# Attention with transposes that lag the scores by two pairs of tiles in place of one, and queries masked on POOL ahead of a wait

## The chip, the cores and the metric

The kernel runs on one core of a Trainium2 chip. The metric is the device time of one execution in microseconds (us); the time given for a kernel is the median of its runs. A core has TensorE (PE), VectorE (DVE), ScalarE (ACT), GpSimd (POOL) and SyncE (SP, which issues the DMAs here). Each works through its own queue in order, and they wait for one another by semaphores.

## The reference

One block of a hybrid network on an input of 4 x 512 x 128: `x + attention(norm(x))`, then a routed feed-forward layer, a state-space layer and a second feed-forward layer, each added to its input. The change touches the attention alone. It has 16 heads of 8 dimensions over 512 positions:

```python
qx, kx, vx = (split_head(x @ W.T) for W in (Wq, Wk, Wv))
srel = srel_skew(jnp.einsum('bhnd,hmd->bhnm', qx, ex))
qk = (jnp.einsum('bhnd,bhmd->bhnm', qx, kx) + srel) * inv_dim
atten = jax.nn.softmax(qk - mask, axis=-1)          # causal mask
out = jnp.einsum('bhnm,bhmd->bhnd', atten, vx)
```

## The kernel before

The kernel has three stages: `project` (normalisation and the projections, which go to DRAM in parts), `attend` (this change) and `mix` (the rest). In the profile `attend` runs from about 54 to 370 us.

**Tiles.** A tile holds 32 query positions of all four batches, 128 rows in all. A head has 16 tiles (`TILES`); tile n sees (n + 1) x 32 keys, so the tiles of a head grow from 32 to 512 columns and the next head starts at 32 again. Four tiles make a row (`PER`); tiles in row t need t + 1 transposes of 128 x 128. Two heads make a pass (`HP`, `STEPS` = 32 tiles) and eight passes make the stage, written as a loop whose first `LAG` steps stand ahead of it.

**What happens to one tile m.** TensorE computes the scores (`scores`: L603 the relative term in float32, L609 the product with the keys in bfloat16 parts, L613 the causal mask, which is last and raises `s_ok`). VectorE takes the row maximum (L528, `max_ok`). ScalarE computes the exponential (L569, `p_ok`). TensorE transposes it (`turn`, L623, `tr_ok`) into one of two banks, and the copy out of the bank goes to VectorE for even tiles (L534) and ScalarE for odd tiles (L575), each raising its `ev`. When a row of four tiles is complete, TensorE multiplies by the values (`values`, L637: 8, 16, 24 or 32 matmuls for rows 0 to 3, `pv_ok`). Behind a head's last row VectorE copies the result out (L538), TensorE turns it (`turn_out`, L644) and VectorE divides (L543, L546).

**The order.** It is written out by hand: each engine runs `step(it, m)` for m = 0, 1, 2 and so on. TensorE issues the scores of tile m in each step. In odd steps it adds the values of tile m - `PV`, if that ends a row, then the transposes of tiles m - `TURN` - 1 and m - `TURN`, then a `turn_out` for m - `TURN_OUT`. VectorE issues the maximum of m and in odd steps the output copy, the copy of m - `TURN` - 1 and the division; ScalarE the exponential of m and in odd steps the copy of m - `TURN`. The numbers are shared by all engines. Four banks hold scores: the scores of m wait for the exponential of m - 4. Two banks hold transposes: those of m wait for the copy of m - 2. The values wait for the copies of the last two tiles of their row:

```python
for k in (m - 1, m):
    pe.wait_ge(ev[k % 2], it * STEPS // 2 + k // 2 + 1)
```

**POOL.** For the head of the next pass, POOL multiplies the queries by a mask in two parts (L501, the first quarter of the blocks and the rest, each when its DMA has landed) and copies the head's values (L506). `head(it, i)` does that; ahead of it POOL waits for the head's last scores (`s_ok`) and its last values product (`pv_ok`). The scores of the next pass wait for the masked queries (`qd_ok`); a whole other head lies between. SyncE loads the next queries and keys when the head's last scores are done (L212, L205, L473, L475).

Of the kernel before, what the change touches and what calls it, by code (L numbers as in the profile page):

```python
# [22 lines left out]
NT = N // P  # L23
# [10 lines left out]
HP = 2  # L34
# [77 lines left out]
def hybrid_kernel(nc, x, consts, wq, wk, wv, wp, bp, relx, w_in, conv_w, conv_rows, conv_b, dt_bias, a_log,  # L112
# [7 lines left out]
    with ctx:  # L120
        def sb(name, shape, dt=fp32):
            return ctx.enter_context(nc.sbuf_tensor(name, shape, dt))

        def sem(name):
            return ctx.enter_context(nc.semaphore(name))

        psum = ctx.enter_context(nc.psum_tensor("psum", [P, 8, 512], fp32))
        bank = [psum[:, i, :] for i in range(8)]


        cst = sb("cst", [P, C_W])
        ident = cst[:, C_ID:C_ID + P]
        eps = sb("eps", [P, 1])
        ones = sb("ones", [1, P])
        o_all = sb("o_all", [P, NB, NT, D])

        x_all = sb("x_all", [P, NB * NT, D])
        w = MixWeights(sb, head_sel, chunk_sel)
        w_ok = sem("weights_in")

        with ExitStack() as mem:
            a = AttentionBuffers(nc, sem, mem)
            v_all = a.v_all
            weights = w.loads(w_in, conv_w, conv_rows, conv_b, dt_bias, a_log, norm_w, norm_b, w_out, gate, expert, wp, bp)
            project(nc, sem, bank, x, consts, wq, wk, wv, cst, ident, eps, ones, x_all, weights, w_ok, relx, v_all, q_parts, k_parts, q_late, a)
            attend(nc, sem, bank, cst, ident, relx, v_all, o_all, q_parts, k_parts, q_late, a, x_all, w, w_ok)
        mix(nc, sem, psum, bank, cst, ident, eps, ones, o_all, x_all, w, w_ok, cum_parts, out)
# [262 lines left out]
def attend(nc, sem, bank, cst, ident, relx, v_all, o_all, q_parts, k_parts, q_late, a, x_all, w, w_ok):  # L410
# [8 lines left out]

    PASSES = H // HP  # L420
    STEPS = HP * TILES
    TURN, PV, TURN_OUT = 2, 4, 6
    LAG = TURN_OUT
    qp_h = q_parts.rearrange("s i (h d) j n -> h s i d j n", d=HD)
    kp_h = k_parts.rearrange("s h i d j n -> h s i d j n")
# [9 lines left out]
    pv_ok = sem("b_out")  # L435
# [42 lines left out]
    with nc.Block() as block:  # L478
        @block.sync
        def _(sp):  # L480

            for i in range(HP):
                if i:
                    for k in range(2):
                        load_queries(sp, q_late, a, i, i, k).then_inc(q_in[i][k], 16)
                load_parts(sp, i, i)
            with sp.Fori(0, PASSES - 1) as it:
                for i in range(HP):
                    sp.wait_ge(s_ok, it * STEPS + (i + 1) * TILES)
                    sp.wait_ge(ready[i], 16 * (LOADS - 1))  # L490
                    for k in range(2):
                        load_queries(sp, q_late, a, it * HP + HP + i, i, k).then_inc(q_in[i][k], 16)
                    load_relative(sp, relx, a, it * HP + HP + i, i).then_inc(ready[i], 16)
                    load_parts(sp, it * HP + HP + i, i)

        @block.gpsimd
        def _(pool):
            def head(it, i):
                for k, blocks in enumerate((slice(0, FIRST), slice(FIRST, N // QB))):
                    pool.wait_ge(q_in[i][k], it * 16 + 16)  # L500
                    nc.gpsimd.tensor_tensor(  # L501
                        qd[i][:, blocks, :].rearrange("p k (b a) -> p b k a", a=QB),
                        qr[i][:, :, :].rearrange("p b (k a) -> p b k a", a=QB)[:, :, blocks, :],
                        cst[:, C_QM:C_QM + QB].unsqueeze(1).unsqueeze(1).to_broadcast([P, NB, blocks.stop - blocks.start, QB]),
                        ALU.mult).then_inc(qd_ok, 1)
                nc.gpsimd.tensor_copy(vh[i][:, :, 0:HD], v_all[:, :, bass.ds((it * HP + i) * HD, HD)]).then_inc(vh_ok, 1)  # L506

            for i in range(HP):
                head(0, i)

            pool.wait_ge(w_ok, 16 * WEIGHTS)
            nc.gpsimd.tensor_tensor(x_all[:, :, :], x_all[:, :, :], w.bp[:, :].unsqueeze(1).to_broadcast([P, NB * NT, D]), ALU.add)
            with pool.Fori(1, PASSES) as it:
                for i in range(HP):
                    pool.wait_ge(s_ok, it * STEPS - (HP - 1 - i) * TILES)
                    pool.wait_ge(pv_ok, it * HP * NT - (HP - 1 - i) * NT)
                    head(it, i)

        @block.vector
        def _(dve):  # L520
# [1226 lines left out]
```

## Time and profile before

| | us |
|---|---|
| median of 3 runs (656.33 to 659.87) | 658.0 |
| the profiled execution | 663.95 |
| its span, first to last instruction | 662.1 |
| TensorE busy in the span | 564.5 |
| VectorE busy | 432.9 |
| ScalarE busy | 328.7 |
| POOL busy | 193.5 |

The mean granted TensorE clock was 0.929 of full speed. The profile is that of one execution; its span is nearly all of that execution's time, and it is a little above the median of the runs. Matmuls overlap in TensorE's pipeline and their ends are modelled, so the start of the next instruction says more than the end of the last.

### The profile page before, as it was taken

What the parts mean: (1) busy time and instruction counts of PE and PEld (TensorE: products, weight loads), DVE (VectorE), ACT (ScalarE), POOL (GpSimd) and SP (SyncE); (2) the same over time, 40 slices, a digit from 0 to 9 for tenths busy, and PEclk for the clock granted to TensorE, in tenths of its full rate; (3) what the DMA queues carried; (4) which work ended last, traced back from release to release, by engine and by line L of the source; (5) the groups of instructions that cost most, each with busy time, mean ns of one, the idle gap of its engine ahead of it and who ended that gap; (6) DMA issues with size and microseconds to landing.
All of it is one profiled execution on the core that took longest, in us unless ns stands there. A gap on an engine that the chain in (4) does not pass through costs nothing. (4 is left out here: it accounts for less than half of the span.)

```text
span 662.1 us, 21773 instructions
## 1 busy us (share of the span) xinstructions
PE 564.5 (85%) x8300; PEld 357.3 (54%) x8300; DVE 432.9 (65%) x1239; ACT 328.7 (50%) x691; POOL 193.5 (29%) x165
## 2 busy tenths in 40 slices
PE   3517899999999999999999686978969869779785
PEld 2304566666666666666666543545646436446562
DVE  6523556566665656666665458868976796869767
ACT  2423455555555555555555422567722515577423
POOL 4026202333321233331120423006832340048422
PEclk9867999999999999999999978799988896989969
DMA  8972432344443234444310430010000100000001
GB/s 205 266 226 82 109 79 85 80 116 116 110 104 82 79 88 116 116 109 104 90 47 2 135 105 1 0 25 15 3 1 1 35 2 0 17 21 3 2 0 33
DMA packets 40309, 46.56 MB, mean 70 GB/s; under 512 B 7104, under 2 KB 31936, under 8 KB 40256
## 3 DMA queue, kind: packets, MB, share of 16 engines
q1 hardware_dynamic: 40256, 45.85, 26.3%
q8 instruction: 33, 0.54, 0.3%
q14 instruction: 20, 0.16, 0.1%
HBM read 38.63 MB, written 7.21 MB: 69 GB/s over the span
## 5 line engine op out<-in xcount | busy, mean ns | idle before, releaser
L569 ACT ACTIVATE pr<-psum,negm 128x32 f32<-128x32 f32 (+15 forms) x256 | 121.9, 487 | 128.4 <-DVE negm L528 125.5
L603 PE MATMUL psum<-rel,qd 128*32 128x32 f32 (+15 forms) x2048 | 162.7, 403 | 19.3 <-DMA qs<-q_parts 19.3
L528 DVE TENSOR_REDUCE negm<-psum 128x1 f32<-128x32 f32 (+15 forms) x256 | 111.5, 441 | 92.0 <-PE psum L613 86.8
L501 POOL TENSOR_TENSOR qd<-qr,cst 128x512 f32<-128x512 f32 (+1 forms) x32 | 76.3, 2383 | 243.0 <-PE psum L637 182.4
L623 PE MATMUL psum<-cst,pr 128*128 128x128 f32 x640 | 98.4, 285 | 0.5 <-DVE pt L534 0.4
L623 PEld LDWEIGHTS psum<-cst,pr 128*128 128x128 f32 x640 | 67.8, 141 | 21.1 <-issue 12.7
L534 DVE COPY pt<-psum 128x128 f32<-128x128 f32 (+3 forms) x128 | 62.2, 486 | 23.5 <-PE psum L623 23.1
L609 PE MATMUL psum<-ks,qs 96*32 96x32 bf16 (+15 forms) x1024 | 77.1, 283 | 0.0
L575 ACT ACTIVATE pt<-psum 128x128 f32<-128x128 f32 (+3 forms) x128 | 55.5, 433 | 26.6 <-PE psum L623 25.6
L1473 PE MATMUL psum<-ex_sb,c_xnT 128*128 128x512 f32 x128 | 62.4, 638 | 2.7 <-DVE res L1017 2.6
L603 PEld LDWEIGHTS psum<-rel,qd 128*32 128x32 f32 x2048 | 40.6, 111 | 44.1 <-DMA qs<-q_parts 19.6
L1017 DVE SCALAR_TENSOR_TENSOR res<-psum,onehot,res 128x128 f32<-128x128 f32 x192 | 51.9, 344 | 10.0 <-PE psum L1473 6.3
L613 PE MATMUL psum<-mneg,msel 128*32 128x32 bf16 x1024 | 50.9, 180 | 0.0
L637 PE MATMUL psum<-pt,vh 128*32 128x128 f32 x1280 | 47.2, 274 | 4.1 <-issue 1.7
L613 PEld LDWEIGHTS psum<-mneg,msel 128*32 128x32 bf16 x1024 | 30.6, 100 | 32.0 <-issue 26.0
L609 PEld LDWEIGHTS psum<-ks,qs 96*32 96x32 bf16 x1024 | 30.2, 98 | 29.6 <-issue 22.4
L892 POOL TENSOR_TENSOR lm<-lm,gm 128x1024 f32<-128x1024 f32 x16 | 37.8, 2361 | 21.2 <-ACT lm L1359 13.0
L1473 PEld LDWEIGHTS psum<-ex_sb,c_xnT 128*128 128x128 f32 x128 | 25.4, 207 | 33.8 <-issue 24.5
L637 PEld LDWEIGHTS psum<-pt,vh 128*32 128x32 f32 x1280 | 31.7, 110 | 8.5 <-issue 5.1
L1284 ACT ACTIVATE weighed<-psum,onehot 128x128 f32<-128x128 f32 x64 | 17.4, 383 | 29.2 <-PE psum L1473 16.5
L1041 DVE SCALAR_TENSOR_TENSOR xbc<-psum,cw_sb,xbc 128x511 f32<-128x511 f32 (+2 forms) x36 | 26.7, 746 | 3.8 <-ACT xbc L1317 2.9
L883 POOL TENSOR_TENSOR c_turned<-xd,dec 128x256 f32<-128x256 f32 x16 | 10.1, 631 | 63.3 <-ACT dec L1350 63.3
(179 smaller groups left out, 784.2 us busy)
## 6 DMA issues: line engine op xcount, KB each, us to landing
qr<-q_late SPq DMA_DIRECT2D x16, 768.0 KB, 6.7
rel<-in_relx SPq DMA_DIRECT2D x16, 272.0 KB, 6.4
qr<-q_late SPq DMA_DIRECT2D x16, 256.0 KB, 4.0
q_parts<-qpt SPq DMA_DIRECT2D x12, 256.0 KB, 4.6
qs<-q_parts SPq DMA_DIRECT2D x16, 192.0 KB
cum_l<-in_head_sel SPq DMA_DIRECT2D x8, 384.0 KB, 7.4
qs<-q_parts SPq DMA_DIRECT2D x16, 128.0 KB
k_parts<-kpt SPq DMA_DIRECT2D x12, 128.0 KB, 5.0
```

The source lines that it names most:

```text
L501: nc.gpsimd.tensor_tensor(qd[i][:, blocks, :].rearrange("p k (b a) -> p b k a", a=QB), qr[i][:, :, :].rearrange("p b (k a) -> p b k a", a= ...
L528: nc.vector.tensor_reduce(negm[:, m % STEPS:m % STEPS + 1], s_bank[m % S_BANKS][:, 0:(n + 1) * TQ], AX.X, ALU.max, negate=True).then_inc(m ...
L534: nc.vector.tensor_copy(pt[t][:, :, r, :], t_bank[m % T_BANKS][:, 0:(t + 1) * P].rearrange("p (j m) -> p j m", m=P)).then_inc(ev[0], 1)
L569: nc.scalar.activation(pr[n][:, 0:(n + 1) * TQ], s_bank[m % S_BANKS][:, 0:(n + 1) * TQ], ACT.Exp, bias=negm[:, m % STEPS:m % STEPS + 1]).t ...
L575: nc.scalar.activation(pt[t][:, :, r, :], t_bank[m % T_BANKS][:, 0:(t + 1) * P].rearrange("p (j m) -> p j m", m=P), ACT.Copy).then_inc(ev[ ...
L603: nc.tensor.matmul(s[row:row + 32, 0:w], qd[i][:, first // QB, 32 * c:32 * c + 32], rel[i][:, N - first:N - first + w], start=True, stop=F ...
L609: nc.tensor.matmul(s[row:row + 32, 0:w], qs[i][:, c, 2 * first:2 * first + 2 * QB], ks[i][:, c, 0:w], start=False, stop=False, skip_group_ ...
L613: last = nc.tensor.matmul(s[32 * c:32 * c + 32, w - TQ:w], a.msel[:, 32 * c:32 * c + 32], a.mneg[:, :], start=False, stop=True, skip_group ...
L623: last = nc.tensor.transpose(t_bank[m % T_BANKS][:, j * P:(j + 1) * P], pr[n][:, j * P:(j + 1) * P], ident)
L637: last = nc.tensor.matmul(o_banks[i][VW * b:VW * b + VW, t * P:(t + 1) * P], vh[i][:, b * NT + j, :], keys[:, :, place(b), :], start=(j == ...
L1017: nc.vector.scalar_tensor_tensor(out=res[:, n, :], in0=bank[2 + u % EX_BANKS][:, e * D:(e + 1) * D], scalar=onehot[:, n, k * E // 2 + e:k ...
L1473: nc.tensor.matmul(bank[2 + u % EX_BANKS], tile(n), w.ex[:, 4 * k:4 * k + 4, :].rearrange("p e d -> p (e d)"), start=True, stop=True).then ...
```

## The change

The three lags that all engines share grow by two steps: the transposes and their copies run four and five tiles behind the scores (two and three before), the values products six (four), and the turn of a finished head eight (six). The loop's lead-in, `LAG`, follows. On POOL, the wait for the head's last values product moves from ahead of the two masks to ahead of the copy of the values.

```diff
-    TURN, PV, TURN_OUT = 2, 4, 6
+    TURN, PV, TURN_OUT = 4, 6, 8
...
-            def head(it, i):
+            def head(it, i, written=None):
                 for k, blocks in enumerate((slice(0, FIRST), slice(FIRST, N // QB))):
                     pool.wait_ge(q_in[i][k], it * 16 + 16)
...
                         ALU.mult).then_inc(qd_ok, 1)
+                if written is not None:
+                    pool.wait_ge(pv_ok, written)
                 nc.gpsimd.tensor_copy(vh[i][:, :, 0:HD], v_all[:, :, bass.ds((it * HP + i) * HD, HD)]).then_inc(vh_ok, 1)
...
                     pool.wait_ge(s_ok, it * STEPS - (HP - 1 - i) * TILES)
-                    pool.wait_ge(pv_ok, it * HP * NT - (HP - 1 - i) * NT)
-                    head(it, i)
+                    head(it, i, it * HP * NT - (HP - 1 - i) * NT)
```

## Rows read from the trace of the kernel before

**Rows 1.** The page: the span and TensorE's busy time, share, instructions.

```profile
span 662.1 us, 21773 instructions
...
PE 564.5 (85%) x8300; PEld 357.3 (54%) x8300; DVE 432.9 (65%) x1239; ACT 328.7 (50%) x691; POOL 193.5 (29%) x165
```

**Rows 2.** Waits, 54 to 375 us: engine, line, waited for, total us, times, longest.

```profile
PEld psum L637 <- issue: 5.1, 16, 1.9
...
PEld psum L623 <- ACT pr L569: 3.8, 17, 0.6
```

**Rows 3.** Windows: one head, busy us by engine, granted clock, DMA.

```profile
113.55:132.85 19.30, 19.20 (x382) 12.30 (x381) 11.97 (x31) 10.59 (x24) 5.02 (x3) 1.00 0.38 99
```

**Rows 4.** Timeline of TensorE around a head boundary: start us, us, line.

```profile
108.65 0.20 PE L613 MATMUL psum<-mneg,msel 128*32 128x32 bf16 x4
...
108.78 0.87 PE L623 MATMUL psum<-cst,pr 128*128 128x128 f32 x6
...
109.58 1.01 PE L603 MATMUL psum<-rel,qd 128*32 128x480 f32 x8
...
111.73 0.20 PE L613 MATMUL psum<-mneg,msel 128*32 128x32 bf16 x4
...
111.76 0.84 PE L637 MATMUL psum<-pt,vh 128*32 128x128 f32 x24
...
112.53 1.09 PE L623 MATMUL psum<-cst,pr 128*128 128x128 f32 x8
...
113.55 0.27 PE L603 MATMUL psum<-rel,qd 128*32 128x32 f32 x8
...
113.84 0.20 PE L613 MATMUL psum<-mneg,msel 128*32 128x32 bf16 x4
...
115.54 0.20 PE L613 MATMUL psum<-mneg,msel 128*32 128x32 bf16 x4
...
115.84 1.08 PE L637 MATMUL psum<-pt,vh 128*32 128x128 f32 x32
...
117.22 0.48 PE L603 MATMUL psum<-rel,qd 128*32 128x160 f32 x8
...
118.04 0.20 PE L613 MATMUL psum<-mneg,msel 128*32 128x32 bf16 x4
```

**Rows 5.** Timeline of VectorE and ScalarE around the same boundary.

```profile
106.23 0.58 ACT L569 ACTIVATE pr<-psum,negm 128x384 f32<-128x384 f32 x1 [0.32 <-DVE negm L528]
...
109.56 0.64 ACT L569 ACTIVATE pr<-psum,negm 128x448 f32<-128x448 f32 x1 [0.40 <-DVE negm L528]
...
110.10 0.48 ACT L575 ACTIVATE pt<-psum 128x384 f32<-128x384 f32 x1
...
111.99 0.69 DVE L528 TENSOR_REDUCE negm<-psum 128x1 f32<-128x512 f32 x1 [0.45 <-PE psum L613]
...
112.71 0.69 ACT L569 ACTIVATE pr<-psum,negm 128x512 f32<-128x512 f32 x1 [0.48 <-DVE negm L528]
...
115.10 0.60 ACT L575 ACTIVATE pt<-psum 128x512 f32<-128x512 f32 x1 [0.40 <-PE psum L623]
```

**Rows 6.** Timeline at the end of the stage.

```profile
362.62 0.20 PE L613 MATMUL psum<-mneg,msel 128*32 128x32 bf16 x4
...
366.05 0.60 ACT L575 ACTIVATE pt<-psum 128x512 f32<-128x512 f32 x1 [0.91 <-PE psum L623]
...
366.79 1.08 PE L637 MATMUL psum<-pt,vh 128*32 128x128 f32 x32 [0.78 <-ACT pt L575]
```

**Rows 7.** Timeline of POOL around the boundary of rows 4.

```profile
117.12 1.29 POOL L501 TENSOR_TENSOR qd<-qr,cst 128x512 f32<-128x512 f32 x1 [12.97 <-PE psum L637]
119.18 3.50 POOL L501 TENSOR_TENSOR qd<-qr,cst 128x1536 f32<-128x1536 f32 x1 [0.77 <-DMA qr<-q_late]
```

**Rows 8.** Windows: the stage's start and its end; columns as in rows 3.

```profile
54.00:60.00 6.00, 5.57 (x124) 3.82 (x128) 2.30 (x9) 2.48 (x8) 4.15 (x2) 0.56 0.22 82
...
366.00:370.00 4.00, 1.75 (x37) 1.26 (x36) 1.59 (x7) 0.60 (x1) 0.00 (x0) 1.00 0.00 0
```

## The prediction

> **What bounds the kernel now.** I read the page's busy times first: TensorE is busy for 85% of the span [rows 1]. I then asked for the waits in the attention stage alone. There TensorE hardly waits for anybody: the weight loads ahead of the values products (L637) stopped 16 times, for 5.1 us in all and 1.9 us at most, and those ahead of the transposes (L623) waited for an exponential for 3.8 us in 17 cases together [rows 2]. The windows confirm it: a head takes 19.30 us, TensorE is busy for 19.20 us of it, at a granted clock of 1.00 [rows 3]. So the order and the stops of TensorE's own queue set the length of this stage, and the other engines matter only where they make that queue stop. The transposes have next to nothing to gain from more lead.
>
> I write S, M, E, T, C for the scores, maximum, exponential, transposes and copy of one tile (0 to 15 in a head; even copies on VectorE, odd ones on ScalarE), and V2, V3 for the values products of the third and fourth row (tiles 8 to 11, 12 to 15). A pair is two tiles, and ScalarE's order in a pair is E, E, C.
>
> **The change part by part: where the order moves.** In each pair TensorE issues its two scores, a values product if one is due, then two tiles' transposes. Before, T10 and T11 run in the pair of S12 and S13, the long scores S14 and S15 follow, then V2. After, T10 and T11 run behind S14 and S15, then come S0 and S1 of the next head, the shortest of all, then V2. V2 needs C11, and ScalarE now issues C11 behind E15, where it was behind E13. V3 in turn moves from behind S2 and S3 to behind S4 and S5, which are longer. V0 and V1 fall behind S8 and S9, S12 and S13: long covers, no wait.
>
> **The new wait, V2 for C11.** I count from the start of S15's last matmuls, 111.73 us in the boundary shown. TensorE reaches V2 after 0.13 us of the usual gap ahead of transposes (108.65 to 108.78), 0.80 us for six transposes (108.78 to 109.58), 0.29 us for S0 and S1 (113.55 to 113.84) and 0.03 us (111.73 to 111.76): 1.25 us [rows 4]. C11 is ready later: M15 starts at 111.99, E15 at 112.71 and ends at 113.40, that is at 1.67 us. A copy begins up to 0.10 us ahead of the end of the exponential before it (E13 ends at 110.20, C11 starts at 110.10) and lasts 0.48 us [rows 5]. V starts 0.14 us behind the end of its last copy (366.65 to 366.79 in the drain) [rows 6]. So V2 starts at 1.67 - 0.10 + 0.48 + 0.14 = 2.19 us, and the queue stops for 2.19 - 1.25 = 0.94 us. Behind V2 stand T12 and T13 and the next head's S2 on: all of it moves. The bounds are 0.80 us (no delay behind the copy) and 1.04 us (no overlap on ScalarE).
>
> **The wait that goes, V3 for C15.** Before, V3 starts at 115.84, 0.30 us behind the start of S3's last matmuls, where V2 needs 0.03 us [rows 4]. C15 ends at 115.70 [rows 5], and 0.14 us behind that is 115.84: this is a wait of 0.27 us, and the waits list has such stops ahead of L637 at the head boundaries [rows 2]. After, S4 and S5 stand between T15 and V3. They cover 0.82 us (117.22 to 118.04 [rows 4]) and 0.03 us; C15, behind an E3 that is done by then, needs 0.10 us to start, 0.60 us (115.10 to 115.70) and 0.14 us, 0.84 us in all. That just fits, so 0.27 us is gained; it cannot be more, and if E3 is late it is less.
>
> Net per boundary 0.94 - 0.27 = 0.67 us, at 15 boundaries between 16 heads: 10.05 us.
>
> **The end of the stage.** The last head has no next scores to run. V2 would start at 362.62 [rows 6] + 2.19 = 364.81 and last 0.77 us (111.76 to 112.53 [rows 4]), so T12 starts at 365.58. Before, it starts 0.80 us behind the same mark (111.73 to 112.53 [rows 4]), at 363.42: 2.16 us later, and what follows (T14, V3, the last turn) keeps its order and its waits. But S15 comes 0.90 us earlier there, since T10 and T11 (0.80 us, and 0.10 us of gap) are still to come. Net 1.26 us. At the start of the stage the first transposes come a pair later, and the exponentials free the score banks in time: nothing.
>
> **The masks on POOL.** They may now start when the scores of the head are done and the queries have landed. In the boundary shown the first mask started at 117.12 behind V3, and the second, larger one waited 0.77 us for its DMA and ran from 119.18 to 122.68 [rows 7]. The DMA holds the second one as before, so the end of the two does not move; and the scores that need them begin at about 132.85 [rows 3], 10 us later. The edit is worth nothing because the whole other head hides it. Without it the masks would follow V3 at its new place, some 2.5 us later by the same additions, still hidden. Of the edited engines' queues, nothing else stands behind POOL's wait but the copy of the values, needed later than the masks. SyncE's loads wait for scores only and stay.
>
> **Sum.** 10.05 + 1.26 = 11.3 us. The profiled execution's span of 662.1 us would become 673.4 us. That execution took 663.95 us, 0.9% over the median of 658.0 us, so I add the 11.3 us to the median: 669.3 us, 1.7% slower.
>
> **Rivals.** (1) Not slower: the gap ahead of each group of transposes is itself a wait for a late exponential, and two pairs of lag remove it. It is 0.13 us where a values product shows 0.03 us [rows 4]; 0.10 us at 128 groups (8 pairs of 16 heads) would give back 12.8 us, and at every second of them 6.4 us. That makes 656.5 to 662.9 us. Against it: the transposes at 108.78 use E10 and E11, and E11 had ended at 106.81 [rows 5], 1.97 us before. It decides from 8 us given back on.
> (2) The first mask, now earlier, runs beside VectorE's copies and maxima around the boundary and holds them up. Its 1.29 us [rows 7] at 14 boundaries is at most 18 us: 687 us. Against it: both masks run beside VectorE's work already, and the waits list has no stop of TensorE that comes of it [rows 2].
> (3) The stops make the clock fall. In the stage's first 6 us the granted clock is 0.56 in the mean, mostly the lower of its two levels (1.2 GHz) [rows 8]; 0.44 of 6 us, 2.6 us, are lost in that. Once at each of 15 boundaries it would be 39 us more: 708 us. Against it: in the drain, with 1.75 us busy of 4, the clock stays at 1.00 (2.4 GHz) [rows 8]. The Trainium skill (TensorE: Matmul & The Clock Gate, "A second HAM failure mode: psum-queue depth-cycling") tells of a kernel whose short idle spells between groups of matmuls, bank after bank, let the clock go back and forth; by that rule this rival would hold. The heads of before, with a 0.27 us stop each, stay at 1.00 and don't bear it out [rows 3].
> That the change does not do what it says has its place in the forecast: each pair's second transposes still need the bank that the ScalarE copy behind the last two exponentials frees, so the lag buys no real lead.
>
> **How the numbers follow.** The likeliest case, 0.83, gives 669.3 us. Its own bounds: 15 times 0.53 to 0.77 us (0.80 and 1.04 us, less 0.27 us), with 1.1 to 1.4 us at the end, are 9 to 13 us; the stop of 1.9 us [rows 2] may come or go, and the runs shown spread by 2 us to each side: 664 to 674 us. Rival 1 has 0.09, rival 2 0.05, rival 3 0.03. To leave no more than 2 in 10 out I reach towards rivals 1 and 2: 661 to 676 us. About 0.5% (3.3 us) is what a measurement of this kernel tells from no change: slower 0.90 (the likeliest, rivals 2 and 3, less a small part of the likeliest's lower end), same 0.07 and faster 0.03 (rival 1).
>
> **What would show it.** In the profile after: a stop of about 0.9 us on TensorE ahead of the values product with 24 matmuls, released by ScalarE's copy, once a head; no stop ahead of the one with 32; a head of about 19.97 us; the first mask earlier, the second not; all heads at clock 1.00. I would be wrong if the product with 24 matmuls does not stop, if the gap ahead of transposes shrinks from 0.13 us, or if the second mask or the next head's first scores come late.

## The result and the profile after

The changed kernel takes 700.6 us (median of 4 runs, 697.29 to 704.57), the kernel before 658.9 us (4 runs, 656.33 to 660.99). The ratio is 1.064 with a 95% interval of 1.057 to 1.071: 41.7 us slower, where 11.3 us were forecast.

The page of the changed kernel: the span, the busy times, and the queue that fetches instructions (packets, MB, share).

```profile
span 695.5 us, 21745 instructions
...
PE 567.3 (82%) x8300; PEld 355.9 (51%) x8300; DVE 433.5 (62%) x1239; ACT 327.9 (47%) x691; POOL 193.2 (28%) x165
...
q8 instruction: 60, 0.98, 0.6%
```

The same queue on the page of the kernel before, a row that I had passed over:

```profile
q8 instruction: 33, 0.54, 0.3%
```

TensorE does the same work (564.5 us busy before [rows 1], 567.3 us after) in a longer time. The attention stage, from the first scores to the first instruction of the next stage, runs from 54.62 to 411.24 us, 356.6 us; before it was 54.43 to 370.47 us, 316.0 us. So 40.6 us are lost in there. The last stage, which no edit here touches, took 284.3 us in this profile and 291.6 us before; over the profiles of all runs below it took 284 to 296 us. Its spread is part of every total, so for gains of a few us the length of a head is the firmer reading.

Waits of the changed kernel in that stage (54 to 420 us), columns as in rows 2; lines stand one further down now (L604 for L603, L638 for L637).

```profile
PE psum L604 <- issue: 18.0, 13, 4.0
...
PE psum L638 <- ACT pt L576: 13.6, 17, 1.2
...
PEld psum L624 <- ACT pr L570: 3.2, 16, 0.2
...
PEld psum L638 <- issue: 0.8, 3, 0.3
```

Two rows stand out against [rows 2]. One is the wait of the values product for ScalarE's copy (once, for 0.8 us, before), which was forecast. The other, 13 stops ahead of scores that nothing in the profile releases ("issue"), up to 4.0 us long, was not. The transposes' waits for exponentials are what they were (3.2 us, 3.8 us before): the lag bought nothing there.

The forecast wait, in the timeline of a head boundary (the one that answers to rows 4 and 5):

```profile
131.95 0.20 PE L614 MATMUL psum<-mneg,msel 128*32 128x32 bf16 x4
...
132.08 0.88 PE L624 MATMUL psum<-cst,pr 128*128 128x128 f32 x6
...
132.88 0.27 PE L604 MATMUL psum<-rel,qd 128*32 128x32 f32 x8
...
132.93 0.69 ACT L570 ACTIVATE pr<-psum,negm 128x512 f32<-128x512 f32 x1 [0.48 <-DVE negm L529]
...
133.17 0.20 PE L614 MATMUL psum<-mneg,msel 128*32 128x32 bf16 x4
...
133.52 0.48 ACT L576 ACTIVATE pt<-psum 128x384 f32<-128x384 f32 x1
...
134.15 0.86 PE L638 MATMUL psum<-pt,vh 128*32 128x128 f32 x24 [0.78 <-ACT pt L576]
...
138.48 0.20 PE L614 MATMUL psum<-mneg,msel 128*32 128x32 bf16 x4
...
138.51 1.08 PE L638 MATMUL psum<-pt,vh 128*32 128x128 f32 x32
```

From the mark (131.95) V2 starts 2.20 us later, behind E15 (to 133.62) and C11 (133.52 to 134.00); 2.19 us were forecast. Against the 1.25 us at which TensorE would have been there this is a delay of 0.95 us; the row's 0.78 us counts from the modelled end of the matmuls ahead. V3 follows the last scores by 0.03 us, as forecast: its wait is gone. This head lasts 20.00 us (112.88 to 132.88), against 19.30 us in [rows 3].

POOL in the same stretch:

```profile
136.37 1.28 POOL L501 TENSOR_TENSOR qd<-qr,cst 128x512 f32<-128x512 f32 x1 [12.76 <-DMA qr<-q_late]
139.96 3.47 POOL L501 TENSOR_TENSOR qd<-qr,cst 128x1536 f32<-128x1536 f32 x1 [2.31 <-DMA qr<-q_late]
```

The first mask now starts ahead of V3, when its DMA lands, and the second waits longer for its own DMA than in [rows 7].

The stops that were not forecast, in the timeline of TensorE:

```profile
141.38 0.60 PE L645 MATMUL psum<-cst,ot 128*128 128x128 f32 x4
145.39 0.69 PE L604 MATMUL psum<-rel,qd 128*32 128x288 f32 x8 [3.41 <-issue]
...
148.77 0.75 PE L604 MATMUL psum<-rel,qd 128*32 128x320 f32 x2 [1.90 <-issue]
...
236.13 1.19 PE L604 MATMUL psum<-rel,qd 128*32 128x288 f32 x8 [4.01 <-issue]
```

The scores of 288 columns are tile 8 of a head. With a lead-in of eight steps this is where the loop's body begins: the three long stops (3.40 to 4.01 us) stand where TensorE jumps back. They come at every second jump. The shorter stops stand elsewhere: those of 0.30 to 1.90 us behind a long one are in the body's second tile (the row with 320 columns), four of 0.65 to 1.14 us are in the last tile of the body, and three of 0.16 to 0.45 us at tile 8 of the body's other head. After 4.01 us of stop the same matmuls take 1.19 us in place of 0.69 us. The windows show the clock (columns as in rows 3):

```profile
120.00:140.00 20.00, 19.22 (x384) 12.29 (x387) 11.97 (x31) 10.58 (x25) 4.93 (x4) 1.00 0.36 94
140.00:160.00 20.00, 14.69 (x196) 7.34 (x199) 7.55 (x20) 5.87 (x13) 3.66 (x2) 0.83 0.09 30
...
320.00:340.00 20.00, 16.03 (x226) 8.10 (x218) 8.22 (x21) 6.67 (x14) 3.09 (x2) 0.83 0.08 27
```

In the head with V2's stop alone the granted clock stays at 1.00; in the two windows with a long stop at the jump back, the back edge, its mean falls to 0.83. The heads with the three long stops have 0.88, 0.88 and 0.87 over 28.31, 27.65 and 27.28 us: by an estimate from these, some 10 us are lost to the lower clock, beside 18.0 us of stops.

So 60 instruction packets stand against 33, and the long stops lie at the loop's back edge. The theory that I took to the chip: TensorE's loop now lies at a place in its code where part of it has to be fetched again in each pass (the code theory). The rival: the longer lags themselves stop TensorE there (the order theory). The change moves the code: the lead-in holds the scores of eight tiles in place of six, and a tile's scores are 16 matmuls and 16 weight loads (x8, x4 and x4 in the timeline), so the loop starts 64 instructions later.

The trace also says when the packets came. The kernel before fetches none from 102 to 331 us, which is nearly all of its loop behind the first pass. The changed kernel fetches nine in each of three windows, 140 to 189, 231 to 279 and 320 to 370 us:

```profile
q8 instruction: 9, 0.15, 1.5%
...
q8 instruction: 9, 0.15, 1.5%
...
q8 instruction: 9, 0.15, 1.4%
```

These are the three passes that begin with a long stop; between them, and from 100 to 140 us, there is no packet. Three times nine are the whole difference between 60 and 33. So the code is fetched again in every second pass here, and not in each as the theory had it.

### The profile page after: what moved, and what is told of

It reads as the page before. It is cut to its first block and busy times, and to the rows that moved or that the text cites. A ratio compares the mean times of both kernels' runs of the same rounds, so it can differ in the third digit from the quotient of the medians.

```text
span 695.5 us, 21745 instructions
## 1 busy us (share of the span) xinstructions
PE 567.3 (82%) x8300; PEld 355.9 (51%) x8300; DVE 433.5 (62%) x1239; ACT 327.9 (47%) x691; POOL 193.2 (28%) x165
## 5 line engine op out<-in xcount | busy, mean ns | idle before, releaser
L604 PE MATMUL psum<-rel,qd 128*32 128x32 f32 (+15 forms) x2048 | 173.0, 409 | 38.2 <-DMA qs<-q_parts 20.2
L610 PE MATMUL psum<-ks,qs 96*32 96x32 bf16 (+15 forms) x1024 | 82.7, 287 | 0.0
L604 PEld LDWEIGHTS psum<-rel,qd 128*32 128x32 f32 x2048 | 42.7, 112 | 64.4 <-issue 34.5
L638 PE MATMUL psum<-pt,vh 128*32 128x128 f32 x1280 | 51.8, 277 | 13.6 <-ACT pt L576 13.6
L1474 PE MATMUL psum<-ex_sb,c_xnT 128*128 128x512 f32 x128 | 60.1, 619 | 3.3 <-DVE res L1018 3.3
L614 PE MATMUL psum<-mneg,msel 128*32 128x32 bf16 x1024 | 54.3, 182 | 0.0
L614 PEld LDWEIGHTS psum<-mneg,msel 128*32 128x32 bf16 x1024 | 32.6, 101 | 33.0 <-issue 26.8
L610 PEld LDWEIGHTS psum<-ks,qs 96*32 96x32 bf16 x1024 | 31.8, 99 | 33.8 <-issue 28.7
L638 PEld LDWEIGHTS psum<-pt,vh 128*32 128x32 f32 x1280 | 33.8, 110 | 17.8 <-DVE pt L535 15.2
```

Of the source, the lines that this page charges most:

```text
L604: nc.tensor.matmul(s[row:row + 32, 0:w], qd[i][:, first // QB, 32 * c:32 * c + 32], rel[i][:, N - first:N - first + w], start=True, stop=F ...
L610: nc.tensor.matmul(s[row:row + 32, 0:w], qs[i][:, c, 2 * first:2 * first + 2 * QB], ks[i][:, c, 0:w], start=False, stop=False, skip_group_ ...
L614: last = nc.tensor.matmul(s[32 * c:32 * c + 32, w - TQ:w], a.msel[:, 32 * c:32 * c + 32], a.mneg[:, :], start=False, stop=True, skip_group ...
L638: last = nc.tensor.matmul(o_banks[i][VW * b:VW * b + VW, t * P:(t + 1) * P], vh[i][:, b * NT + j, :], keys[:, :, place(b), :], start=(j == ...
L1474: nc.tensor.matmul(bank[2 + u % EX_BANKS], tile(n), w.ex[:, 4 * k:4 * k + 4, :].rearrange("p e d -> p (e d)"), start=True, stop=True).then ...
```

## The experiments

Added instructions are waits on a semaphore that has long been raised, two waits to an instruction, ahead of TensorE's first step of the stage. Every time stands beside the kernel before on the same chip.

**1. The changed kernel with 96 more instructions.**

```diff
+            for _ in range(192):
+                pe.wait_ge(w_ok, 16)
             steps(pe, step)
```

> The changed kernel with 96 more instructions on TensorE ahead of the attention loop: 192 waits on a semaphore that is long satisfied, two to an instruction, issued while TensorE waits for its first loads. The code theory (the 18 us of stops put down to issue, and the low clock behind them, come of where TensorE's loop body lies in its instruction memory, and the body is fetched again on each pass) expects the stops to go, the instruction queue to fall from 60 packets to some 33, and 670 us (658.9 plus the 11.3 us of the forecast). The order theory (the longer lags themselves stop TensorE at the loop's back edge) expects 700 us and 60 packets.

Measured: 682.8 us against 660.9 us, ratio 1.034 (1.027 to 1.041), 33 packets, none of them from 106 to 330 us, and no stop at the back edge.

```profile
215.63 0.27 PE L604 MATMUL psum<-rel,qd 128*32 128x32 f32 x8
216.89 0.86 PE L638 MATMUL psum<-pt,vh 128*32 128x128 f32 x24 [0.78 <-ACT pt L576]
235.63 0.27 PE L604 MATMUL psum<-rel,qd 128*32 128x32 f32 x8
```

Every later head is 20.00 us (215.63 to 235.63), V2's stop among it. The order theory falls. The time is still 13 us above the 670 us expected. The stage is 331.9 us here (52.80 to 384.74), 15.9 us more than before. Its first loop pass, where the code comes in for the first time, had two stops in place of one (2.38 and 2.00 us; a packet starts some 2.6 us ahead of the end of each), and its two heads are 6.7 us over 20.00 us each, where they were 1.9 us over 19.30 us: 4.8 us of the 15.9 us. What is left for the order is 11.1 us; 11.3 us were forecast. The remaining 6 us lie outside the stage or in the spread: the last stage, which the edit does not touch, took 295.0 us in this run's profile and 291.6 us before.

**2. and 3. The kernel before with 64 and with 192 more instructions** (the same edit, with 128 and 384 waits).

> The kernel before with 64 more instructions on TensorE ahead of its loop, so that the loop starts as many instructions into the code as in the changed kernel. The code theory expects some 50 to 60 instruction packets, stops of 1 to 5 us at the loop's back edge and about 688 us (658.9 plus 29). The order theory, and the theory that the change's lost time is all waits between engines, expect 659 us and 33 packets.

> The kernel before with 192 more instructions at the same place. If where the loop lies counts, and not how much code there is, this one is good again: 659 us and some 33 to 35 packets. If any added code costs, it is at least as slow as with 64: 688 us or more.

Measured: with 64, 706.0 us (ratio 1.066, 1.056 to 1.075), more than the changed kernel itself and 18 us more than expected; with 192, 664.4 us (1.007, 1.003 to 1.011) and 32 packets. The page and the waits of the run with 64:

```profile
q8 instruction: 69, 1.13, 0.7%
...
PE psum L603 <- issue: 29.3, 13, 5.5
```

The same work in the same order stops 13 times, and the stage is 44.1 us longer. The four long stops (4.55 to 5.48 us) now stand ahead of tile 6, where this loop begins, and each opens a pass with nine packets: 36 in all, the difference between 69 and 33. More code is not the cause, for 192 is good again. Its 3.5 us fit the added waits: the first scores came 7.3 us later (61.77 us in place of 54.43 us), and the stage was 2.5 us shorter, as its first pass ran without a stop.

**4. The mask part alone** (lags 2, 4 and 6).

```diff
-                    pool.wait_ge(pv_ok, it * HP * NT - (HP - 1 - i) * NT)
-                    head(it, i)
+                    head(it, i, it * HP * NT - (HP - 1 - i) * NT)
```

> The kernel before with the POOL edit alone: the lags stay 2, 4 and 6. The forecast's step says that a whole other head hides the masks: 659 us within 0.5%. The rival, that the earlier mask holds VectorE up, expects up to 18 us more, 677 us.

Measured: 658.9 us against 660.9 us, ratio 0.999 (0.994 to 1.004); heads of 19.30 us. The POOL part is worth nothing, and the rival about VectorE falls.

**5. The values products later still.**

```diff
-    TURN, PV, TURN_OUT = 2, 4, 6
+    TURN, PV, TURN_OUT = 4, 8, 10
```

> The changed kernel's transposes (four and five tiles behind the scores) with the values products eight tiles behind and the turn of a head ten, POOL as before, and 22 more instructions on TensorE ahead of its loop, so that the loop starts at the same place in the code as in the run with 96. V2 then has S0 and S1, T12 and T13, S2 and S3 between itself and T11. The wait theory (V2 waits for a copy that stands behind E15) expects no stop ahead of either values product, a head of 19.0 us in place of 20.0 us, and some 15 us less than the run with 96: 667 us. If the lag of the transposes itself costs time, a head stays at 19.7 us or more and the time near 680 us.

Measured: 655.0 us against 662.4 us, ratio 0.993 (0.989 to 0.997), 33 packets. A head takes 19.01 us:

```profile
208.35 0.27 PE L603 MATMUL psum<-rel,qd 128*32 128x32 f32 x8
...
227.36 0.27 PE L603 MATMUL psum<-rel,qd 128*32 128x32 f32 x8
```

Transposes that lag by two pairs cost nothing by themselves. Only V2's place behind the two shortest scores did. The time is below the 667 us expected: that was 15 us off run 1, whose first pass stopped longer, and whose last stage took 295.0 us in its profile against 284.1 us here.

**6. The copy ahead of the second exponential** (ScalarE alone, in the kernel of run 1).

```diff
+                if m % 2 and due(it, m - TURN):
+                    turned_copy(it, m - TURN)
                 if due(it, m):
                     probabilities(it, m)
-                if m % 2 and due(it, m - TURN):
-                    turned_copy(it, m - TURN)
```

> The changed kernel with 96 more instructions on TensorE, and on ScalarE the copy of a pair ahead of the second exponential of that pair in place of behind it. TensorE's order is untouched. The wait theory expects the stop ahead of V2 to shrink from 0.94 us to about 0.3 us (T11 ends 0.93 us behind the mark, the copy takes 0.48 us and the product follows 0.14 us later, 1.57 us, and TensorE is there at 1.25 us), a head of 19.4 us and 673 us. If C11 behind E15 is not the cause, the head stays at 20.0 us and the time at 683 us.

Measured: 668.2 us against 662.4 us, ratio 1.011 (1.002 to 1.019); 14.6 us less than run 1, on another chip. The head is 19.48 us and the stop ahead of V2 0.26 us:

```profile
208.90 0.27 PE L604 MATMUL psum<-rel,qd 128*32 128x32 f32 x8
209.64 0.86 PE L638 MATMUL psum<-pt,vh 128*32 128x128 f32 x24 [0.26 <-ACT pt L576]
228.38 0.27 PE L604 MATMUL psum<-rel,qd 128*32 128x32 f32 x8
```

TensorE's order and code are those of run 1, so C11's place behind E15 is what made V2 wait. The stage is 12.1 us shorter than in run 1: 7 us are 14 heads of 0.52 us less, and most of the rest is the second stop in the first pass, which does not occur here.

**7. and 8. Values later with the transposes as before, and the kernel before at the same place in the code.** The added instructions are 118 and 192; 60 of each stand in the stage before, where TensorE waits for its weights.

```diff
-    TURN, PV, TURN_OUT = 2, 4, 6
+    TURN, PV, TURN_OUT = 2, 6, 8
```

> The lags 2, 6 and 8: transposes as before, values products two tiles later, with 118 more instructions on TensorE ahead of the loop so that it starts where the loop of the good run with 192 does. 60 of them stand in the stage before, where TensorE waits for its weights. The wait theory expects V3's wait of 0.27 us to go and no new one: a head of 19.03 us, 4 us less than the kernel before, 655 us. The code theory expects 32 or 33 instruction packets. If one of them is wrong it is no faster than 659 us.

> The kernel before with 192 more instructions ahead of TensorE's loop, 60 of them in the stage before, so that the first scores are not late for them. The code theory expects 32 or 33 instruction packets, no stop in the first pass either and 657 to 659 us: it is what the run with lags 2, 6 and 8 is to be held against.

Measured against 662.4 us: 652.9 us, ratio 0.990 (0.986 to 0.995), and 656.9 us, ratio 0.997 (0.993 to 1.001); 32 packets each. Run 7 is the fastest of those repeated, 1.0% below the kernel before. Its heads:

```profile
208.71 0.27 PE L605 MATMUL psum<-rel,qd 128*32 128x32 f32 x8
...
227.74 0.27 PE L605 MATMUL psum<-rel,qd 128*32 128x32 f32 x8
```

19.03 us against 19.30 us: V3's wait of 0.27 us is gone, which is 4 us at 15 boundaries. As much stands between the medians of runs 7 and 8 (652.9 and 656.9 us), but that it is the same 4 us is not shown: in the two profiled executions the stage took 313.8 and 313.3 us, since run 7 stopped for 1.74 us in its first pass and run 8 did not.

**9. The same lags with nothing added.**

> The lags 2, 6 and 8 without any instructions added. The longer lead-in puts the loop 74 instructions further into the code than before, next to its place in the changed kernel (64 further). The code theory expects it in the bad region: 55 to 70 instruction packets, stops at the back edge, and about 690 us (658.9 less 4, plus 29 to 44), though the order of the work is the best of all runs. If the order alone decides, 655 us.

Measured: 693.2 us (median of 4: 701.40, 703.30, 684.95 and 651.51) against 662.9 us; 60 packets in the profiled execution of 701.4 us, three times nine of them in three passes of the loop as in the changed kernel, and the stage is 44.7 us longer than in run 7. The best order of all is a loss where the code lies badly. With so wide a scatter the ratio has no interval; why one execution took 651.5 us at the same place is open. The place alone does not settle it: at a bad place three passes of this execution and four of run 2 fetched again, and no profile shows the passes of the execution of 651.5 us.

**10. to 12. Where the bad region lies** (one execution each, the kernel before with 64, 256 and 640 waits).

> The kernel before with 32 more instructions ahead of TensorE's loop, half way to the run with 64. One look at the instruction packets: 33 if the bad region begins behind this place, 55 to 70 if it begins ahead of it; a step between the two and not a slope is what the code theory expects.

> The kernel before with 128 more instructions ahead of TensorE's loop. The region that is bad with 64 and good with 192 ends on one side of this place or the other: 33 packets or 55 to 70, nothing between. The run with 96 in the changed kernel starts its loop 32 later and is good.

> The kernel before with 320 more instructions, 256 more than the bad run with 64. If the place counts by the position in a packet of 256 instructions, this one is bad again: 55 to 70 packets and stops at each back edge. If the loop has only to lie far enough into the code, it is good like the run with 192: 33 packets. The first scores come some 25 us late in any case, for the added instructions outlast the loads, so its total time is not to be compared.

With 32: 33 packets, 662.0 us. With 128: 32 packets, 654.4 us. With 320, 70 packets and 731.2 us, the stops included:

```profile
q8 instruction: 70, 1.15, 0.7%
...
PE psum L603 <- issue: 72.8, 13, 41.3
```

41.3 us of that is the run through the added waits ahead of the first scores; the other 12 stops, 31.5 us, are like those of the run with 64, and the stage is 49.9 us longer than before. Ordered by how far the loop's start is moved against the kernel before (the longer lead-ins themselves move it by 64 in the changed kernel, 74 in run 9 and 138 in run 5):

| moved by | run | packets |
|---|---|---|
| 0 | before, 4 | 33 |
| 32 | 10 | 33 |
| 64 | changed kernel, 2 | 60, 69 |
| 74 | 9 | 60 |
| 128 | 11 | 32 |
| 160 | 1, 5, 6 | 33 |
| 192 | 3, 7, 8 | 32 |
| 320 | 12 | 70 |

The bad region lies between 32 and 128, and it is back 256 instructions further on. In the profiles of all good places no packet comes from 106 to 330 us. 0.54 MB in 33 packets are 16 KB each.

## Why the prediction was wrong, point by point

**What bounds the kernel: right.** TensorE's own queue set the stage, and the transposes gained nothing from more lead (3.2 us of waits after, 3.8 us before).

**The wait of V2: right.** V2 starts 2.20 us behind the mark, 2.19 us forecast, in the last head too (401.20 to 403.40 us), and run 6 shows its cause.

**V3's wait that goes: right.** 0.03 us behind S5's last matmuls, and heads of 19.03 us in run 7.

**Net per boundary, and the end: right in size.** 20.00 - 19.30 = 0.70 us a head (0.67 us forecast) and 11.1 us for all of the order in run 1 (11.3 us forecast). In run 1 the first head is 2.4 us shorter than before and the stretch behind the last head's start 3.7 us longer: net 1.3 us, 1.26 us forecast.

**The masks: right.** Run 4 is level with before, ratio 0.999.

**The failed step** is the last sentence of the end of the stage: "At the start of the stage the first transposes come a pair later, and the exponentials free the score banks in time: nothing." Two more steps of lead-in are 64 more instructions ahead of TensorE's loop, and they were not nothing. The sum lacked a term for where the loop lies. Two of the prediction's own signs fail with it: only three of the 14 heads between the first and the last take 20.00 us, and not all heads have clock 1.00. From the changed kernel's timeline the 14 heads between the first and the last take 311.4 us (70.78 to 382.14), 31.4 us over 14 times 20.00 us; the first pass had 1.9 us of that before too. That leaves 29.4 us for code fetched again in three passes and the clock behind it, and with the 11.1 us that run 1 shows for the order it makes up the 40.6 us of the stage within a tenth. The prediction did have the trace of it in hand: it let "the stop of 1.9 us" come or go without asking what an issue stop is, and the queue of instruction packets stood on the page. That stop ends at 81.47 us, and a packet starts between 78 and 79 us.

The Trainium skill (Runtime: NRT & Kernel Launch, "Instruction fetch mechanics") says that code comes in blocks of 16 KiB or 256 instructions, that TensorE's instruction memory is 128 KiB, and that a taken branch to a block outside the window has to fetch it before it goes on. The packets of 16 KB and the period of 256 agree. By an estimate from that page's eight blocks, a loop of some 1,610 instructions (1,520 matmuls and weight loads, the rest waits and counters), 6.3 blocks, lies across seven blocks from most starting places and across eight from some 75 of every 256. The bad region found, at least 10 wide and narrower than 96, is in keeping with that, but how many packets TensorE holds, why nine come in a pass, and why not in every pass, was not measured. The page's window of two pages differs from the run: at a good place the loop of more than six blocks runs behind its first pass without a packet (none from 102 to 331 us in the kernel before), and the measurement decides.

**Rivals.** (1) The gap ahead of transposes did not shrink: 0.13 us (131.95 to 132.08), as before. (2) Fell with run 4. (3) The clock did not fall for V2's stop, 1.00 in the heads of 20.00 us; it fell for the long stops at the back edge, which the rival did not name. Its 708 us are nearer to the result than the forecast, by another mechanism.

**The range and the chances.** 661 to 676 us was built from the costs of the order alone. Slower had 0.90; the sign was right, the size off by almost four times.

## What to carry to other kernels

When an edit lengthens or shortens the code ahead of a long hand-written loop, read the instruction queue's packets, pass by pass, and look for issue stops at the loop's back edge before the order is judged; move the loop by some hundred instructions, put where the engine waits anyway, and time it again. A lag shared by several stages moves each of them behind other work: check for each product what now covers the chain in front of it, the shortest cover first. A copy that an engine issues behind another piece of work is ready no sooner than that work, however early its own input is.

## What the runs showed of the hardware that I had not expected

- TensorE's loop of two heads (1,520 matmuls and weight loads, an eighth of those of the stage) costs 29 to 45 us more when its start lies 64 to 74 instructions further than before, and nothing at 32, 128, 160 or 192. 256 further than 64 it costs again. In the profiles at bad places three or four of the seven passes fetch code again, nine packets of 16 KB each time; at good places none does behind the first.
- A wait of TensorE on a raised semaphore is not free: 192 instructions of two such waits took the 27.0 us ahead of the first scores of run 3, 0.14 us each, and 320 took 41.3 us in run 12, 0.13 us each.
- A stop of 4.01 us at the back edge was followed by matmuls of 1.19 us in place of 0.69 us, at a granted clock of 0.50, its lower level (1.2 GHz), from 236 to 240 us and 1.00 again from 244 us; V2's stop of 0.8 us, once a head, left it at 1.00 (2.4 GHz).
